# Single f32 products in place of split ones for attention, shift and k/v, with new order lists

## The chip, the cores and the metric

One Trainium2 chip, eight of its cores, each running the same program on its own part of the data. The time is the device time of the slowest core in microseconds, as the median of several executions. The cores don't talk to each other.

## The reference

Two layers over x of shape (4, 512, 256), all in float32; every step is followed by a residual sum and a layer norm without gain.

```
energy = x^T x per batch; attention = softmax(energy); out = x attention^T
x = LN(x + out)
x = LN(x + relu(x Wup + bup + x A B) Wdown + bdown + ...)      # Wup, Wdown 4-bit, 64 to a scale; adapters of rank 16
x_shift = (roll(x, -256 tokens) W_shift^T) * g + x * (1 - g)   # g = sigmoid(gate)
k, v = LN(x_shift) * gamma + beta, times W_key^T, W_value^T     # 64 states
state_t = state_(t-1) * exp(time_decay) + exp(-exp(time_first) * sigmoid(k_t)) * v_t
x = LN(x + states W_output^T)
x = LN(x + top-2 mixture of 8 experts (256-128-256, gelu) + shared expert (256-256-256))
```

## The kernel before

A core takes one batch row of 512 tokens as four token tiles of 128 (s = 0 to 3) and delivers 256 of them. The early steps are done for all four tiles, the last layer norm and the expert part for two. Everything stays in SBUF; the products go through eight PSUM banks (T, U, D, M, two each).

Products are done as three passes in the reduced type fp32r: each operand is split into a high part, copied by ScalarE, and a low part, which VectorE (or GpSimd for weights) subtracts; the passes are high times high, high times low, low times high. The function `three` issues them. The energy product, the turns through the identity, the scan's output product `outp` and a few small ones are plain f32 matmuls; one of those leaves two records in the trace.

Each step of the kernel has a name with a tile number. Four written-out lists, `ORDER["PE"]`, `["ACT"]`, `["DVE"]` and `["POOL"]`, give the order in which each engine issues its steps; steps on different engines are tied by semaphores only. Each engine works its list strictly in order. The names that matter here:

- `xT`, `PT`, `x1T`, `y2T`, `y3T`, `x3T`: turns. TensorE turns a tile into a T or M bank (line 830, for PT 824), ScalarE copies the high part (422), VectorE subtracts the low part (571). Semaphores turn_ps, turn_hi and turn_lo count all of them in order.
- `fold`, `lora`, `fold_high` (473), `fold_low` (612), `deq` (597): a chunk of the 4-bit weights is scaled, turned, the adapter product added and the sum split.
- `attn.s`: x times attention for tile s, then `ln_sum.n`, `ln_aggr.n` (623, 628), `ln_eps.n` (634, VectorE), `ln_rstd.n` (401, GpSimd) and `ln_apply.n` (640): layer norm n.
- `up.n` and `down.n`: the feed-forward, sixteen steps for two halves of the tokens. `up` waits for the low part of the step before the last one.
- `y2`, `keep` (653), `keep_scale` (503 on ScalarE, 659 on VectorE), `shift.s`, `y3`: residual, the share of x that is kept, the shifted product. Then `kv.h` for a half h, `rbc` (998), `kvn` (717), `kv_tanh`, `kv_exp`, `wkv` (723), `scan` (738), `x2_own` (674), `outp` (1006). `l1_fold` and `centre` make the shift and k/v weights.
- `moe.p.m`: the split of two blocks of the expert up (m = 0) or down (m = 1) weights, high part on ScalarE (459), low part on GpSimd (394, some 1.3 us each). `l1_split` splits the shift, k/v and gate weights the same way.
- `warm` and `hold`: matmuls of zeros on idle banks (837).
- `eup`, `edown`, `logits`, `gT`, `gbc`: the expert part, run by TensorE from 82 us on.

In the kernel before, the steps around the scan stand so in the two lists:

```
PE   ... shift.3 rbc.0 shift.2 kv.0 y3T.3 y3T.2 warm.3.4 kv.1 rbc.1 resid.4.0 warm.0.4 warm.0.4 resid.4.1 outp.0 outp.1 warm.0.7 x3T.0 ...
POOL ... ln_rstd.3.0 ln_rstd.2.1 l1_split.2 moe.2.1 ln_rstd.3.1 moe.3.0 moe.3.1 moe.4.0 b2_split ln_rstd.4.0 ...
```

Of the kernel before, what the change touches and what calls it, by code (L numbers as in the profile page):

```python
# [26 lines left out]
P = 128  # L27
# [34 lines left out]
        y3T.0 down.13 down_last.0 down_last.1 y2T.2 y2T.3 kv_consts shift.3 rbc.0 shift.2 kv.0 y3T.3 y3T.2 warm.3.4 kv.1 rbc.1
        resid.4.0 warm.0.4 warm.0.4 resid.4.1 outp.0 outp.1 warm.0.7 x3T.0 x3T.1 resid.5.0 logits.0 eup_high.0 logits.1 eup.0
        resid.5.1 eup.1 eup.2 eup.3 eup.4 edown.0 gT eup.5 edown.1 eup.6 gbc.0 gbc.1 gbc.2 eup.7 gbias eup.8 gbc.3 edown.2
        edown.3 eup.9 edown.4 edown.5 edown.6 edown.7 edown_last.0 edown_last.1
    """,
    "ACT": """
        lora_up xT.0 softmax.0 softmax.1 xT.1 soft_scale.0 soft_scale.1 fold_high.0 PT.0 PT.1 fold_high.1 lora_dn x1T.0 x1T.1
        up.0 up.1 fold_high.2 fold_high.3 up.2 xT.2 xT.3 fold_high.4 up.3 up.4 fold_high.5 gate_consts up.5 fold_high.6 moe.0.0
        fold_high.7 up.6 up.7 x1T.2 x1T.3 b2_high up.8 up.9 up.10 moe.0.1 up.11 l1_split.0 y2T.1 up.12 l1_split.1 y2T.0 moe.1.0  # L70
        up.13 keep_scale.0 moe.1.1 up.14 up.15 y3T.1 y3T.0 moe.2.0 moe.2.1 moe.3.0 y2T.2 y2T.3 moe.3.1 moe.4.0 l1_split.2
        moe.4.1 keep_scale.2 y3T.3 y3T.2 kv_copy.0 kv_tanh.0 kv_copy.1 kv_exp.0 kv_tanh.1 kv_exp.1 gelu_table x3T.0 x3T.1 eup.0
        eparts.0 eup.1 gating eup.2 eup.3 eparts.1 eup.4 gT eup.5 eup.6 eparts.2 eparts.3 eup.7 eup.8 eparts.4 eparts.5
# [5 lines left out]
        x1T.1 lora_dn deq.3 up.0 up.1 fold_low.2 deq.4 up.2 fold_low.3 xT.2 xT.3 fold_low.4 up.3 deq.6 deq.5 up.4 ln_sum.1.2
        ln_sum.1.3 ln_aggr.1.2 ln_aggr.1.3 ln_eps.1.1 fold_low.5 ln_apply.1.2 deq.7 ln_apply.1.3 up.5 fold_low.6 fold_low.7  # L80
        up.6 up.7 x1T.2 x1T.3 l1_fold y2.0 y2.1 up.8 up.9 centre ln_sum.2.0 up.10 up.11 ln_aggr.2.0 ln_sum.2.1 ln_aggr.2.1
        y2T.1 ln_eps.2.0 up.12 keep.1 y2T.0 keep.0 keep_scale.1 up.13 y3.1 y3.0 ln_sum.3.0 ln_sum.3.1 up.14 up.15 ln_aggr.3.0
        ln_aggr.3.1 y3T.0 ln_eps.3.0 y3T.1 y2.2 y2.3 ln_sum.2.2 ln_sum.2.3 y2T.2 ln_aggr.2.3 ln_aggr.2.2 y2T.3 ln_eps.2.1
        keep.2 keep.3 kv_consts keep_scale.3 y3.3 y3.2 ln_sum.3.3 ln_sum.3.2 ln_aggr.3.3 y3T.3 ln_aggr.3.2 y3T.2 ln_eps.3.1
        kvn.0 x2_own.1 kvn.1 wkv.0 scan.0 x2_own.3 wkv.1 scan.1 ln_sum.4.0 ln_aggr.4.0 ln_sum.4.1 ln_eps.4.0 ln_aggr.4.1
        ln_eps.4.1 ln_apply.4.0 ln_apply.4.1 x3T.0 x3T.1 gating eparts.0 gates gates_write eparts.1 egate.2 egate.3 egate.4
        eparts.2 eparts.3 egate.5 eparts.4 egate.6 eparts.5 egate.7 egate.8 eparts.6 egate.9 eparts.7 eparts.8 eparts.9
# [1083 lines left out]
```

## Time and profile before

| | |
|---|---|
| median of 3 runs | 106.56 us (106.25 to 107.06) |
| the profiled execution | 106.5 us |
| its span, slowest core (core 0) | 105.0 us |
| spans of the eight cores | 102.2 to 105.0 us |
| mean granted TensorE clock, core 0 | 0.939 of full speed |
| TensorE matmul busy | 85.8 us (82%), 557 records |
| VectorE busy | 67.8 us (65%), 180 instructions |
| ScalarE busy | 54.3 us (52%), 122 instructions |
| GpSimd busy | 29.6 us (28%), 42 instructions |

The profile is of one execution, on its slowest core. The span is from the first to the last instruction; the time has some 1.5 us around it. The shares are means over the span; the stretches of the kernel have different limits, so they are read one by one from the timeline and the chain of waits. Times in a timeline are in microseconds from the span's start.

### The profile page before, as it was taken

What the parts mean: (1) busy time and instruction counts of PE and PEld (TensorE: products, weight loads), DVE (VectorE), ACT (ScalarE), POOL (GpSimd) and SP (SyncE); (2) the same over time, 40 slices, a digit from 0 to 9 for tenths busy, and PEclk for the clock granted to TensorE, in tenths of its full rate; (3) what the DMA queues carried; (4) which work ended last, traced back from release to release, by engine and by line L of the source; (5) the groups of instructions that cost most, each with busy time, mean ns of one, the idle gap of its engine ahead of it and who ended that gap; (6) DMA issues with size and microseconds to landing.
All of it is one profiled execution on the core that took longest, in us unless ns stands there. A gap on an engine that the chain in (4) does not pass through costs nothing.

```text
span 105.0 us, 2193 instructions; the slowest of 8 cores (102.2 to 105.0 us)
## 1 busy us (share of the span) xinstructions
PE 85.8 (82%) x557; PEld 71.4 (68%) x557; DVE 67.8 (65%) x180; ACT 54.3 (52%) x122; POOL 29.6 (28%) x42
## 2 busy tenths in 40 slices
PE   4959299458969699999999984893599999999920
PEld 1428187327959599999999784551336999889910
DVE  5102988579797682867798898968563371448471
ACT  4007886526863574956997792575002166465200
POOL 6300000200000209300599946299234000000040
PEclk9999957999999999999999999999855899999995
DMA  1999999300000000570000000000000000000003
GB/s 50 204 166 265 309 415 403 109 0 0 6 3 0 0 0 6 187 312 0 9 0 0 0 0 6 0 6 3 0 0 0 0 0 0 0 6 0 0 0 100
DMA packets 1954, 6.74 MB, mean 64 GB/s; under 512 B 237, under 2 KB 647, under 8 KB 1671
## 3 DMA queue, kind: packets, MB, share of 16 engines
q1 hardware_dynamic: 1943, 6.61, 20.1%
q8 instruction: 5, 0.08, 0.4%
q14 instruction: 6, 0.05, 0.1%
HBM read 6.34 MB, written 0.26 MB: 63 GB/s over the span
## 4 chain that ended last, share of the span: by engine, by line
PE 61%; DVE 16%; issue 8%; DMA 5%; ACT 3%; POOL 1%; SPq 1%; DVEq 1%; ACTq 0%; POOLq 0%
PE D L808 18%; PE U L808 9%; PE U L1050 8%; DMA cols<-d_cols 5%; PE U L837 4%; PE T L830 4%; PE M L808 3%; PE D L862 3%; PE M L848 2%; DVE mdn_hi L606 2%; DVE stage_q L597 2%; PE D L1006 2%; DVE prob L723 2%; DVE states L738 1%; PE U L862 1%
## 5 line engine op out<-in xcount | busy, mean ns | idle before, releaser
L401 POOL TENSOR_TENSOR rstd<-veps,mhalf 128x2 f32<-128x2 f32 (+1 forms) x10 | 6.7, 673 | 60.4 <-DVE veps L634 60.4
L837 PE MATMUL U<-zeros 128*128 128x512 bf16 x29 | 10.1, 508 | 1.5 <-DVE zeros L559 1.5
L486 ACT ACTIVATE r_hi<-U,cols 128x256 fp32r<-128x256 f32 x16 | 7.6, 476 | 6.3 <-PE U L808 6.3
L808 PE MATMUL U<-x1T_hi,up_w_hi 128*128 128x256 f32 x32 | 9.6, 300 | 1.2 <-DVE x1T_lo L571 1.2
L685 DVE TENSOR_TENSOR r_lo<-U,r_hi 128x256 fp32r<-128x256 f32 x16 | 6.8, 422 | 3.9 <-ACT U L487 3.0
L808 PE MATMUL D<-dn_w_hi,r_hi 128*128 128x256 f32 x32 | 9.2, 288 | 0.0
L808 PE MATMUL D<-dn_w_lo,r_hi 128*128 128x256 f32 x32 | 9.0, 282 | 0.0
L808 PE MATMUL D<-dn_w_hi,r_lo 128*128 128x256 f32 x32 | 9.0, 282 | 0.0
L808 PE MATMUL U<-x1T_lo,up_w_hi 128*128 128x256 f32 x32 | 9.0, 282 | 0.0
L808 PE MATMUL U<-x1T_hi,up_w_lo 128*128 128x256 f32 x32 | 9.0, 282 | 0.0
L467 ACT ACTIVATE mdn_hi<-late 16x1280 fp32r<-16x1280 f32 (+2 forms) x6 | 5.5, 912 | 6.2 <-DMA late<-d_lora 6.1
L606 DVE TENSOR_TENSOR mdn_hi<-late,mdn_hi 16x1024 fp32r<-16x1024 f32 (+1 forms) x4 | 3.3, 816 | 7.0 <-ACT mdn_hi L467 6.9
L539 ACT ACTIVATE stage_s<-U,cols 128x256 f32<-128x256 f32 x10 | 4.8, 477 | 5.8 <-PE U L1050 5.6
L837 PEld LDWEIGHTS U<-zeros 128*128 128x128 bf16 x29 | 3.3, 120 | 6.5 <-issue 5.1
L394 POOL TENSOR_TENSOR mup_lo<-stage_s,mup_hi 128x512 fp32r<-128x512 f32 x5 | 6.6, 1316 | 2.8 <-ACT mup_hi L459 2.8
L830 PE MATMUL T<-cols,x 128*128 128x128 f32 x28 | 5.3, 299 | 2.5 <-DVE x L666 1.3
L808 PEld LDWEIGHTS U<-x1T_hi,up_w_hi 128*128 128x128 f32 x32 | 6.1, 189 | 1.7 <-issue 1.7
L487 ACT ACTIVATE U<-U,cols 128x256 f32<-128x256 f32 x16 | 7.2, 448 | 0.0
L830 PEld LDWEIGHTS T<-cols,x 128*128 128x128 f32 x28 | 3.6, 153 | 4.7 <-issue 4.6
L394 POOL TENSOR_TENSOR mdn_lo<-stage_q,mdn_hi 128x512 fp32r<-128x512 f32 x5 | 6.4, 1279 | 0.0
L808 PEld LDWEIGHTS D<-dn_w_lo,r_hi 128*128 128x128 f32 x32 | 6.1, 191 | 0.0
L808 PEld LDWEIGHTS D<-dn_w_hi,r_hi 128*128 128x128 f32 x32 | 6.1, 191 | 0.0
(187 smaller groups left out, 265.3 us busy)
## 6 DMA issues: line engine op xcount, KB each, us to landing
stage_q<-d_q SPq DMA_DIRECT2D x4, 512.0 KB, 9.6
stage_s<-d_moe_up SPq DMA_DIRECT2D x1, 1280.0 KB, 13.7
stage_q<-d_moe_dn SPq DMA_DIRECT2D x1, 1280.0 KB, 6.6
l<-d_l SPq DMA_DIRECT2D x1, 520.0 KB, 11.1
x<-d_x SPq DMA_DIRECT2D x2, 256.0 KB, 2.9
rows<-d_rows SPq DMA_DIRECT2D x1, 256.0 KB, 10.6
d_out<-x1res SPq DMA_DIRECT2D x2, 128.0 KB, 1.8
late<-d_lora SPq DMA_DIRECT2D x1, 160.0 KB, 5.9
```

The lines of the kernel that those rows point to most:

```text
L394: g.tensor_tensor(hl[1][at], raw[at], f32(hl[0][at]), ALU.subtract).then_inc(moe_lo, 1)
L401: g.tensor_tensor(rstd[n][:, at], veps[n][:, at], mhalf[:, 0:at.stop - at.start], ALU.pow).then_inc(ln_r[n], 1)
L467: a.activation(stack[rows_at, at], lora[:, at], ACT.Copy).then_inc(lora_hi[m], 1)
L486: a.activation(r_hi[r][:], hidden, ACT.Relu, bias=bias).then_inc(hid_hi, 1)
L487: a.activation(hidden, hidden, ACT.Relu, bias=bias).then_inc(hid_r, 1)
L539: a.activation(m_act[u], Ub[u % 2][:, 0:HALF], ACT.Gelu, bias=cols[:, C_B1 + u:C_B1 + u + 1]).then_inc(mhid_r, 1)
L606: v.tensor_tensor(stack[rows_at, at], lora[:, at], f32(stack[K_HI, at]), ALU.subtract).then_inc(lora_lo[m], 1)
L685: v.tensor_tensor(r_lo[r][:], Ub[n % 2][:, 0:HALF], f32(r_hi[r][:]), ALU.subtract).then_inc(hid_lo, 1)
L808: op = mm(dst, w_hl[w][cols_at], m_hl[m][rows_at], start=first and i == 0, stop=last and i == 2, skip_group_check=True)
L830: op = nc.tensor.transpose(turn_bank(name, s)[:, t * P:(t + 1) * P], src[:, t * P:(t + 1) * P], ident)
L837: mm(idle_banks[n][:], zeros[:, 0, :], zeros[:].to_broadcast((P, 4, P)), start=True, stop=True, skip_group_check=True)
L1050: op = mm(Ub[u % 2][:, 0:HALF], mup_hl[w][:, u, t, :], x3T_hl[part][:, t, :], start=part == 0 and t == 0 and w == 0, stop=part == 1 and t ...
```

## The change

- Attention, shift and k/v products become single f32 matmuls. xT, PT, y2T and y3T are kept as f32 tiles, copied by ScalarE, with no low parts; only x1T and x3T stay split. The weights of shift and k/v are used as they are (`shr`, `kvg`), so `l1_split` is left for the gate weights alone (`gw_split`). y3T and x3T get tiles of their own.
- The products wait for turn_hi instead of turn_lo. `turned_low` counts the split turns only.
- moe_hi and moe_lo are a semaphore each for up and down weights; `eup_high` and `edown_slot` wait for the pair of blocks that they use, and ScalarE's `eup.0` for all up parts.
- `pace(event, count)` is new: it waits for an event of the scan's chain and issues warm matmuls.
- All four lists are new. The moe up parts move ahead, the down parts too.

```diff
-        xT.2 xT.3 up.3 fold.4 lora.4 attn.2 up.4 down.0 down.1 attn.3 fold.5 lora.5 up.5 fold.6 lora.6 up.6 down.2 down.3
+        xT.3 up.3 fold.4 lora.4 attn.2 attn.3 up.4 down.0 fold.5 lora.5 up.5 down.1 fold.6 lora.6 up.6 down.2 down.3
...
-        warm.0.8 energy.0 xT.0 energy.1 energy.2 energy.3 xT.1 fold.0 lora.0 PT.0 PT.1 fold.1 lora.1 attn.0 attn.1 fold.2
+        warm.0.8 energy.0 xT.0 energy.1 energy.2 energy.3 fold.0 xT.1 lora.0 PT.0 PT.1 fold.1 lora.1 attn.0 attn.1 fold.2
...
-        resid.4.0 warm.0.4 warm.0.4 resid.4.1 outp.0 outp.1 warm.0.7 x3T.0 x3T.1 resid.5.0 logits.0 eup_high.0
+        resid.4.0 resid.4.1 pace.0.3 pace.1.3 pace.2.3 outp.0 outp.1 warm.0.7 x3T.0 x3T.1 resid.5.0 logits.0 eup_high.0
... ScalarE, from fold_high.2 on
+        fold_high.2 fold_high.3 xT.2 up.2 moe.0.0 xT.3 fold_high.4 up.3 up.4 fold_high.5 moe.1.0 gate_consts moe.2.0
+        fold_high.6 up.5 moe.3.0 up.6 moe.4.0 up.7 fold_high.7 x1T.2 x1T.3 up.8 up.9 b2_high up.10 up.11 gw_split moe.0.1 y2T.1
+        moe.1.1 y2T.0 up.12 up.13 moe.2.1 keep_scale.0 moe.3.1 up.14 up.15 moe.4.1 y3T.1 y3T.0 y2T.2 y2T.3 keep_scale.2 y3T.3
... VectorE, first norm and scan
+        fold_low.0 ln_sum.1.0 fold_low.1 ln_aggr.1.0 ln_sum.1.1 deq.2 ln_aggr.1.1 ln_eps.1.0
+        kvn.0 x2_own.1 x2_own.3 kvn.1 wkv.0 scan.0 wkv.1 scan.1
... GpSimd
+        consts ln_rstd.1.0 moe.0.0 with_bias.0 ln_rstd.1.1 moe.1.0 with_bias.1 gate_consts moe.2.0 moe.3.0 moe.4.0 with_bias.2
+        with_bias.3 moe.0.1 ln_rstd.2.0 gw_split moe.1.1 moe.2.1 b2_split ln_rstd.3.0 moe.3.1 moe.4.1 ln_rstd.2.1 ln_rstd.3.1
+        ln_rstd.4.0 ln_rstd.4.1 ln_rstd.5.0 ln_rstd.5.1
...
+            def pace(event, count):
+                pe.wait_ge((kvn_done, kv_t, kv_e, wkv_done, scan_done)[event], (2, 2, 2, 2, 1)[event])
+                warm(0, count)
...
-                pe.wait_ge(turn_lo, max(turned("PT", 1), turned("xT", s)))
+                pe.wait_ge(turn_hi, max(turned("PT", 0), turned("PT", 1), turned("xT", s)))
...
-                    op = three(presum(1, s), xT_hl, PT_hl, (slice(None), j, tok(s)), (slice(None), j, slice(None)),
-                               j == 0, j == DT - 1)
+                    op = mm(presum(1, s), xT[:, j, tok(s)], PT[:, j, :], start=j == 0, stop=j == DT - 1, skip_group_check=True)
...
-                pe.wait_ge(l1_lo, 1)
-                pe.wait_ge(turn_lo, turned("y2T", s ^ 1))
+                pe.wait_ge(turn_hi, turned("y2T", s ^ 1))
-                    op = three(presum(3, s), y2T_hl, sh_hl, (slice(None), t, tok(s ^ 1)), (slice(None), t, slice(None)),
-                               t == 0, t == DT - 1)
+                    op = mm(presum(3, s), y2T[:, t, tok(s ^ 1)], shr[:, t, :], start=t == 0, stop=t == DT - 1, skip_group_check=True)
...
-                    op = three(Db[h][:, 0:HALF], kv_hl, y3T_hl, (slice(None), t, slice(None)), (slice(None), t, half(h)),
-                               t == 0, t == DT - 1)
+                    op = mm(Db[h][:, 0:HALF], kvg[:, t, :], y3T[:, t, half(h)], start=t == 0, stop=t == DT - 1, skip_group_check=True)
...
-                if u == 0:
-                    pe.wait_ge(moe_lo, NU)
+                pe.wait_ge(moe_lo[0], u // 2 + 1)
```

## Rows read from the trace of the kernel before

**Rows 1.** The page's second part: TensorE's granted clock in 40 slices of the span.

```profile
PEclk9999957999999999999999999999855899999995
```

**Rows 2.** Timeline of TensorE, 28 to 60 us: start, duration, engine, operation, idle before.

```profile
30.31 0.35 PE L808 MATMUL M<-PT_hi,xT_hi 128*128 128x256 f32 x1 [0.80 <-DVE xT_lo L571]
...
36.88 0.63 PE L862 MATMUL D<-cols,stage_q 128*128 128x128 f32 x4 [1.14 <-DVE dn_w_lo L612]
```

**Rows 3.** Chain of waits: start, duration, what. Attention 3, then a mean of shift weights.

```profile
33.64 0.71 PE M L808 x6
...
46.05 0.43 PE M L954 x2
```

**Rows 4.** Groups of VectorE instructions by form: busy, mean ns, idle before.

```profile
L571 DVE TENSOR_TENSOR xT_lo<-T,xT_hi 128x256 fp32r<-128x256 f32 x8 | 3.2, 415 | 0.0
```

**Rows 5.** Timeline of VectorE, 12 to 20 us: fold_low.1 before ln_sum.1.0.

```profile
17.30 0.69 DVE L612 TENSOR_TENSOR up_w_lo<-U,up_w_hi 128x512 fp32r<-128x512 f32 x1 [0.47 <-ACT up_w_hi L473]
```

**Rows 6.** The page's sixth part: transfers with KB and us from issue to landing.

```profile
stage_s<-d_moe_up SPq DMA_DIRECT2D x1, 1280.0 KB, 13.7
```

**Rows 7.** Timeline of all engines, 58 to 71 us: the norms 3 and 2.

```profile
58.54 0.52 DVE L634 TENSOR_SCALAR veps<-mv 128x2 f32<-128x2 f32 x1
...
61.44 0.42 DVE L571 TENSOR_TENSOR xT_lo<-T,xT_hi 128x256 fp32r<-128x256 f32 x1
...
62.43 0.85 POOL L401 TENSOR_TENSOR rstd<-veps,mhalf 128x2 f32<-128x2 f32 x1 [1.49 <-DVE veps L634]
```

**Rows 8.** Timeline, 62 to 75 us: VectorE passes and GpSimd's low parts.

```profile
63.38 1.46 DVE L659 TENSOR_SCALAR late<-late,rstd 128x256 f32<-128x256 f32 x1 [0.46 <-POOL rstd L401]
63.42 1.27 POOL L394 TENSOR_TENSOR mdn_lo<-stage_q,mdn_hi 128x512 fp32r<-128x512 f32 x1
...
69.49 1.27 POOL L394 TENSOR_TENSOR mdn_lo<-stage_q,mdn_hi 128x512 fp32r<-128x512 f32 x1
69.57 1.46 DVE L723 SCALAR_TENSOR_TENSOR prob<-kvn,kvc,x 64x256 f32<-64x256 f32 x1
...
70.71 1.45 POOL L394 TENSOR_TENSOR mup_lo<-stage_s,mup_hi 128x512 fp32r<-128x512 f32 x1
...
71.20 1.23 DVE L738 TENSOR_TENSOR_SCAN states<-decay,prob 64x128 f32<-64x128 f32 x1 [0.17 <-DVE prob L723]
...
72.36 0.49 DVE L674 TENSOR_SCALAR late<-late,mv,rstd 128x256 f32<-128x256 f32 x1
72.78 0.47 DVE L723 SCALAR_TENSOR_TENSOR prob<-kvn,kvc,x 64x256 f32<-64x256 f32 x1
...
73.42 1.42 DVE L738 TENSOR_TENSOR_SCAN states<-decay,states,prob 64x384 f32<-64x384 f32 x1 [0.17 <-DVE prob L723]
```

**Rows 9.** Timeline, 58 to 71 us: the start of kv.1.

```profile
67.54 0.36 PE L808 MATMUL D<-x1T_hi,kv_w_hi 128*128 128x256 f32 x1 [0.30 <-DVE x1T_lo L571]
```

**Rows 10.** Timeline of VectorE, 28 to 60 us: the longest idle spot.

```profile
41.38 0.69 DVE L612 TENSOR_TENSOR dn_w_lo<-D,dn_w_hi 128x512 fp32r<-128x512 f32 x1 [2.14 <-ACT dn_w_hi L473]
```

**Rows 11.** Timeline, 71 to 90 us: outp, warm matmuls, apply, eup_high.0.

```profile
74.99 1.96 PE L1006 MATMUL D<-l,states 64*128 64x256 f32 x4 [1.21 <-DVE states L738]
...
76.89 3.17 PE L837 MATMUL U<-zeros 128*128 128x512 bf16 x7
...
78.36 1.07 DVE L640 TENSOR_SCALAR x<-D,mv,rstd 128x256 f32<-128x256 f32 x2 [0.33 <-POOL rstd L401]
...
82.09 0.36 PE L1050 MATMUL U<-PT_hi,mup_hi 128*128 128x256 f32 x1
```

**Rows 12.** Timeline, three idle spots of TensorE, and busy time and clock of one microsecond.

```profile
13.04 0.63 PE L862 MATMUL U<-cols,stage_q 128*128 128x128 f32 x4 [1.98 <-DVE stage_q L597]
...
65.58 0.80 PE L830 MATMUL T<-cols,x 128*128 128x128 f32 x4 [1.33 <-DVE x L666]
...
73.11 0.67 PE L904 MATMUL D<-late,cols 128*128 128x256 f32 x2 [1.82 <-DVE late L674]
...
75.00:76.00 1.00, 1.00 (x3) 0.81 (x4) 0.00 (x0) 0.00 (x0) 0.00 (x0) 0.54 0.00 0
```

More of the change, by code:

```diff
@@ L62 @@
[L62 to L65, printed above, removed]
+        warm.0.8 energy.0 xT.0 energy.1 energy.2 energy.3 fold.0 xT.1 lora.0 PT.0 PT.1 fold.1 lora.1 attn.0 attn.1 fold.2
@@ new lines @@
+        hold.6 x1T.0 x1T.1 xT.2 up.0 up.1 lora.2 fold.3 lora.3 up.2 xT.3 up.3 fold.4 lora.4 attn.2 attn.3 up.4 down.0 fold.5
+        lora.5 up.5 down.1 fold.6 lora.6 up.6 down.2 down.3 fold.7 up.7 lora.7 down.4 down.5 x1T.2 x1T.3 down.6 down.7 up.8
+        up.9 centre y2T.1 up.10 down.8 up.11 y2T.0 down.9 down.10 up.12 up.13 down.11 shift.0 shift.1 up.14 up.15 y3T.1 down.12
+        y3T.0 down.13 down_last.0 down_last.1 kv_consts y2T.2 y2T.3 shift.3 rbc.0 shift.2 kv.0 y3T.3 y3T.2 warm.3.4 kv.1 rbc.1
@@ L66 @@
+        resid.4.0 resid.4.1 pace.0.3 pace.1.3 pace.2.3 outp.0 outp.1 warm.0.7 x3T.0 x3T.1 resid.5.0 logits.0 eup_high.0
+        logits.1 eup.0 resid.5.1 eup.1 eup.2 eup.3 eup.4 edown.0 gT eup.5 edown.1 gbc.0 eup.6 gbc.1 gbc.2 eup.7 eup.8 gbc.3
+        edown.2 gbias eup.9 edown.3 edown.4 edown.5 edown.6 edown.7 edown_last.0 edown_last.1
     """,
     "ACT": """
-        lora_up xT.0 softmax.0 softmax.1 xT.1 soft_scale.0 soft_scale.1 fold_high.0 PT.0 PT.1 fold_high.1 lora_dn x1T.0 x1T.1
-        up.0 up.1 fold_high.2 fold_high.3 up.2 xT.2 xT.3 fold_high.4 up.3 up.4 fold_high.5 gate_consts up.5 fold_high.6 moe.0.0
@@ L70 @@
[L70 to L73, printed above, removed]
@@ L75 @@
+        y3T.2 kv_copy.0 kv_tanh.0 kv_copy.1 kv_exp.0 kv_tanh.1 kv_exp.1 gelu_table x3T.0 x3T.1 eup.0 eparts.0 eup.1 eup.2
+        gating eup.3 eparts.1 eup.4 gT eup.5 eup.6 eparts.2 eparts.3 eup.7 eup.8 eparts.4 eparts.5 eparts.6 eup.9 eparts.7
+        eparts.8 eparts.9
     """,
     "DVE": """
-        lora_up softmax.0 softmax.1 deq.0 soft_recip.0 xT.0 soft_recip.1 soft_scale.0 soft_scale.1 deq.1 xT.1 PT.0 PT.1
-        fold_low.0 fold_low.1 ln_sum.1.0 ln_aggr.1.0 ln_sum.1.1 deq.2 ln_aggr.1.1 ln_eps.1.0 ln_apply.1.0 ln_apply.1.1 x1T.0
@@ L79 @@
[L79 to L87, printed above, removed]
@@ new lines @@
+        y2.1 up.8 up.9 ln_sum.2.0 centre ln_aggr.2.0 up.10 ln_sum.2.1 up.11 keep.0 ln_aggr.2.1 ln_eps.2.0 keep.1 up.12 up.13
+        keep_scale.1 y3.1 y3.0 ln_sum.3.0 ln_sum.3.1 up.14 up.15 ln_aggr.3.0 ln_aggr.3.1 ln_eps.3.0 y2.2 y2.3 ln_sum.2.2
+        ln_sum.2.3 ln_aggr.2.2 ln_aggr.2.3 ln_eps.2.1 keep.3 kv_consts keep.2 keep_scale.3 y3.3 y3.2 ln_sum.3.3 ln_sum.3.2
+        ln_aggr.3.3 ln_aggr.3.2 ln_eps.3.1 kvn.0 x2_own.1 x2_own.3 kvn.1 wkv.0 scan.0 wkv.1 scan.1 ln_sum.4.0 ln_aggr.4.0
+        ln_sum.4.1 ln_eps.4.0 ln_aggr.4.1 ln_eps.4.1 ln_apply.4.0 ln_apply.4.1 x3T.0 x3T.1 gating gates eparts.0 gates_write
@@ L105, with split_turns @@
 TURN_NO = {s: n for n, s in enumerate(s for s in steps("PE") if s[0] in TURNS)}
+def split_turns(upto):
+    return sum(s[0] in SPLIT and n <= upto for s, n in TURN_NO.items())
 def run(engine, ops):
@@ L202, in build_program @@
         kvr = l1[:, W_KV:W_WO].rearrange("p (t s) -> p t s", t=DT)
-        sh_hl = pair("shift_w", [P, DT, D])
         kvg = sb("kvg", [P, DT, P])
-        kv_hl = pair("kv_w", [P, DT, P])
+        gate_w = l1[:, W_GW:N_L1].rearrange("p (t e) -> p t e", t=DT)
         gw_parts = sb("gate_w", [P, DT, 2 * E], F32R)
@@ L213, in build_program @@
         mean_w = sb("mean_w", [P, P])
-        y3T_hl = x1T_hl
+        y3T = sb("y3T", [P, DT, T])
         states = sb("states", [P, T])
         x3 = sb("x3", [P, 2, D])
-        x3T_hl = PT_hl
+        x3T_hl = pair("x3T", [P, DT, HALF])
         b2 = sb("b2", [GR, D])
@@ L1085, in _ @@
             run("PE", {**{n: (lambda s, n=n: turn(n, s)) for n in TURNS},
-                 "warm": warm, "hold": hold, "energy": energy, "lora": lora_step, "fold": fold, "attn": attn, "resid": resid, "up": up, "down": down,
+                 "warm": warm, "hold": hold, "pace": pace, "energy": energy, "lora": lora_step, "fold": fold, "attn": attn, "resid": resid, "up": up, "down": down,
                  "down_last": down_last, "centre": centre, "kv_consts": kv_consts, "shift": shift, "kv": kv, "rbc": rbc,
```

96 lines of the change are left out of this document (50 added, 46 removed).

## The prediction

> **What bounds the kernel now.** I read the page first: TensorE is busy 82% of the span (the table above), and its clock row falls to half at two places, near 13 to 17 us and near 75 to 82 us [rows 1]. The chain of waits, read next in order of time, says what rules each stretch. Up to 23.6 us it hops between landings, softmax, layer norm and TensorE. From 23.6 to 59.7 us it is TensorE, with two idle spots, 0.80 us for the low part of xT and 1.14 us for the low part of a folded weight [rows 2]. From 59.7 to 75.0 us it is VectorE and its partners, with TensorE mostly waiting. From there to 82 us it is TensorE at 1.2 GHz, and from 82 to 99.7 us TensorE at 2.4 GHz with no hole. So a cheaper matmul or a freed VectorE counts only where that stretch waits for it, and I sum by stretch, on core 0, the longest. Its profiled execution took 106.5 us: 105.0 of span and 1.5 around it. The median shown is 106.56, so both agree within 0.1.
>
> **The products.** Three split matmuls start 0.12 us apart, so a pair of contraction steps takes 0.71; one f32 matmul of 256 columns takes 0.43 [rows 3]. One f32 product instead of three split ones thus costs 0.43 against 0.36: dearer by 0.07, 0.28 for four. Twenty are replaced (8 attention, 8 shift, 4 k/v), +1.4 us of TensorE work in all, of which only those in dense stretches count. The Trainium skill ("FP8 and Floating Point Precision", TensorE Precision Notes) calls true FP32 four passes; taken as four of the 0.12 steps each product would be 0.48, and the twenty together 1.0 us dearer than in my sum. The row of this trace shows 0.43, and I keep the row.
>
> **The low parts.** Fourteen VectorE subtractions go: 12 of xT, y2T and y3T, two of PT, each 0.42 [rows 4], 5.9 us. Most lie beside TensorE work and are worth nothing. They pay where a product or a layer norm waits for them. The low parts of shift_w and kv_w, with the ScalarE copies they are taken from, lie under dense TensorE work: nothing by themselves, but they leave room on the GpSimd queue, which counts below.
>
> **Stretch A, to 20 us.** Attention 0 starts when TensorE is through the fold and adapter products, not when PT's low part is there, so losing that part gains nothing. The new list puts turn xT.1 (0.22 at full clock, 0.44 at half) between fold.0 and lora.0, ahead of PT. And fold_low.1 (0.69), which was done before the first statistics, now stands behind the first of them and ahead of the layer norm [rows 5]. ScalarE gets to fold_high.0 only after PT. I follow the queues: attention 0 ends near 17.9, statistics, fold_low.1, statistics, deq.2, so the norm is ready 0.45 later. Bounds: -0.1 if the queue's earlier softmax steps (xT.0's low part no longer stands between the two reciprocals) cover it, +0.9 if both items land in full. Term +0.45.
>
> **Stretch B, to up.8 (44.5 us).** attn.2 now waits for ScalarE's copy only: its 0.80 goes. attn.3 and down.0 stand ahead of fold.5, and down.1 behind up.5, so 0.72 more work lies between fold.5 and fold.6 and fold.5 is issued sooner: of the 1.14 about 0.1 is left. But ScalarE's queue now holds four moe copies (0.63 each) and gate_consts (1.3) in the stretch of up.5, up.6, up.7 and fold_high.6 and .7. Followed one by one, fold_high.7 ends near 41.0 and its low part near 41.8, where TensorE wants down.6 at 41.3: a new hole of 0.55. Refilling the pipe after a hole (the first matmul shows 0.35, not 0.28) gives 0.2. Four dearer products: +0.28. Term -0.80 - 1.04 + 0.55 - 0.2 + 0.28 = -1.2; bounds -1.8 (no new hole) and 0 (the ScalarE hole reaches 1.75). The copies wait for the landing of d_moe_up, issued at 8.0 and 13.7 us under way [rows 6], so landed by 21.7; they now stand at 28.7 instead of 38.3, still 7 us late enough.
>
> **Stretch C, to 59.7 us.** Dense, four shift products +0.28. A bound of +0.8 for the queue shifts of the GpSimd parts.
>
> **Stretch D, to outp (75.0 us).** This pays most. (1) The two low parts of y2T stand between the y2 statistics and veps (issued 0.33 apart): -0.64. But moe.3.1 and moe.4.1 (1.27 each) now stand ahead of ln_rstd.2.1 on GpSimd, behind ln_rstd.3.0, whose veps comes at 58.5 to 59.1. So they end near 62, and rstd starts at about 62.2 instead of 62.43 [rows 7]. I take -0.2, bounds -0.64 and +0.6. (2) keep_scale.3, a VectorE pass over 128x256, took 1.46: it starts within 0.04 us of a GpSimd moe low part and ends just after it. A pass of the same shape took 0.49 with GpSimd quiet for most of it [rows 8]. In the new list no moe part follows this rstd: -1.0. TensorE then becomes the one that is late: y2T at 60.1, shift.3, rbc.0, shift.2 and kv.0 end near 64.2, so y3T.2 is turned at 64.55 instead of 65.95: -1.4 for (1) and (2) together. (3) kv.1 waited 0.30 for y3T's last low part [rows 9]; it starts after ScalarE's copy, and kv_copy, kv_tanh and kv_exp follow in turn: wkv.0 starts another 0.2 earlier. (4) wkv.0 took 1.46, the second 0.47; scan.0 took 1.23 for 128 columns, where scan.1 takes 1.42 for 384, or 0.5 by share. Both lie under GpSimd's last moe parts and end 0.27 after one of them [rows 8]; all eight cores show it. With those parts done by 62: -1.0 and -0.7. (5) x2_own.3 (0.49) stood between scan.0 and wkv.1; it moves ahead of kvn.1, whose wait for rbc.1 covers it: -0.4. Term -1.4 - 0.2 - 1.0 - 0.7 - 0.4 = -3.7; bounds -4.3 and -2.0 (if half the overlap stays).
>
> The Trainium skill ("SBUF — State Buffer", Who interferes with whom) states that VectorE operations with two SBUF inputs or in a two-port mode and a GpSimd operation that reads SBUF exclude each other for a whole instruction, whoever starts first. The trace agrees by those same end times. By the same rule the change also harms: the five up parts move to 29 to 43 us, beside deq.5 to deq.7 (0.68 each), l1_fold and the keep passes. That stands among the rivals.
>
> From rows alone: VectorE is idle 2.14 us ahead of a folded low part at 41.4 [rows 10], so a blocked pass or two are covered there; for more I add +0.3, bounds 0 and +1.5.
>
> **Stretch E, outp to eup_high.0 (82.09 us).** The four outp records took 1.96 at the lower clock, 0.86 at the higher; the warm matmuls behind them took 3.17 and held x3T to 80.06, though the two apply passes that feed it took 1.07 from 78.36, so its first input was there at 78.9 [rows 11]. The clock fell near 75 us, after TensorE had been idle 1.82 and 1.21 us with 0.67 of work between, and near 13 us, after 1.98 idle; the idle 1.33 ahead of 65.6 brought no fall [rows 12], on no core. The change issues resid.4.1 early and three groups of three warm matmuls (0.64 each) at kvn, tanh and exp, which come about 0.65 apart. That leaves one hole of about 1.5 us under scan.1. I take it that the clock holds. Then outp to eup_high.0: 0.9 to the second outp, 2.5 for statistics, rstd and apply as before (76.95 to 79.43), 0.3 to turn, 0.6 to copy, 0.25 of logits: 4.7 instead of 7.1. Term -2.3; bound 0 if it falls.
>
> **Stretch F.** TensorE work is the same, holes there were none; gating stays ahead of its users: 0, bounds 0.3 either way. pace's waits queue nothing but outp, which needs scan.1 in any case. The new moe_lo waits are met by 43 and 62 us.
>
> **Sum.** +0.45 - 1.2 + 0.28 - 3.7 + 0.3 - 2.3 = -6.2. 106.5 - 6.2 = 100.3 us.
>
> **Rivals.** (a) The clock falls under scan.1 or during outp on at least one core, and the time is that of the slowest. For it: the hole is longer than any that left the clock alone, and all eight cores have to come through it. Against: the warm groups ahead of it. Term E is lost: 100.3 + 2.3 = 102.6. Chance 0.25. (b) GpSimd is the new bound: moe.3.1 and moe.4.1 end late and rstd2.1 with them. Each half microsecond is paid in full up to y3T; at bound values of B, C and D(1), +1.4: 101.7. Chance 0.1. (c) Slower: the early up parts block VectorE. Ten of its passes there read SBUF only (three deq, four l1_fold, two keep, one keep_scale), each dearer by up to 1.46 - 0.47 = 1.0. In place of my 0.3, six of them with no cover bring the time back to 106.0, seven to 107.0, eight to 108.0; it decides from the seventh on, and I price it at eight. Against it: VectorE's idle time there. Chance 0.04. (d) The overlap is a coincidence, the passes stay as long as before and the clock falls: of D only 1.6 remains (without keep_scale.3's share, (4) and half of (5)), so 100.3 + 2.3 + 2.1 = 104.7, and 105.9 if B's gain is gone too. Chance 0.08; its top half is within 1% of no change. The forecast itself (98.9 to 101.3) has 0.53.
>
> A comparison of this kernel can tell about 1% from nothing. Range 98.9 to 102.9: the low end is B and D at their better bounds, the high end takes in (a). Faster 0.92, same 0.04, slower 0.04.
>
> **What would show it.** Right: keep_scale.3 and wkv.0 under 0.6, scan.0 near 0.5, no moe part on GpSimd after 62; no half clock between 70 and 85; no 0.80 idle ahead of attn.2; veps of the first norm some 0.4 later. Wrong: half clock under outp, GpSimd's moe parts still running when rstd2.1 is wanted, holes ahead of down.6 above 1 us, or VectorE passes over 1 us between 29 and 55 us.

## The result and the profile after

The changed kernel takes 100.87 us (100.78 to 101.4, 5 runs), against 106.25 (105.54 to 107.06, 5 runs) of the kernel before beside it. The ratio is 0.9515, 95% interval 0.9463 to 0.9566, so 5.2 us less by the ratio. The ratio compares only executions in which neither half of the chip (cores 0 to 3, 4 to 7) ran over 1% longer at a lower clock, three of the five here, so it is not the quotient of the two medians; the profiled execution is one of the other two. The forecast was 100.3 us with a range of 98.9 to 102.9, and faster. Its profiled execution took 100.86 us, with a span of 99.3 on the slowest core, core 6.

The page after, busy time and the clock row, for [rows 1]:

```profile
PE 83.9 (84%) x538; PEld 69.2 (70%) x538; DVE 62.4 (63%) x166; ACT 52.7 (53%) x120; POOL 27.7 (28%) x40
...
PEclk9999995899999999999999999999999999999999
```

TensorE lost 19 records and 1.9 us of busy time, though the twenty products are dearer: records at half clock last longer (the output product 1.96 before, 1.10 now). VectorE lost 14 instructions and 5.4 us. The half clock near 75 to 82 us is gone. The one near 13 to 17 us is still there.

The timeline of TensorE after (start, duration, engine, operation, idle before), for [rows 2], [rows 9], [rows 11] and [rows 12]:

```profile
42.07 0.36 PE L812 MATMUL D<-dn_w_hi,r_hi 128*128 128x256 f32 x1 [0.35 <-DVE dn_w_lo L616]
...
45.70 0.67 PE L964 MATMUL M<-l,mean_w 128*128 128x256 f32 x2 [0.52 <-DVE kvg L714]
...
68.03 0.67 PE L914 MATMUL D<-late,cols 128*128 128x256 f32 x2 [0.38 <-DVE kvn L721]
68.54 2.10 PE L843 MATMUL U<-zeros 128*128 128x512 bf16 x9
71.08 1.10 PE L1013 MATMUL D<-l,states 64*128 64x256 f32 x4 [0.44 <-DVE states L742]
...
74.46 0.92 PE L836 MATMUL T<-cols,x 128*128 128x128 f32 x4 [0.67 <-DVE x L644]
...
76.23 0.36 PE L1057 MATMUL U<-x3T_hi,mup_hi 128*128 128x256 f32 x1
```

The holes of 0.80 and 1.14 us are gone, and 0.35 (the forecast hole ahead of down.6) and 0.52 (ahead of centre, not forecast) have come. The output product starts after 0.44 us of idle time, at full clock.

VectorE and GpSimd after, for [rows 7] and [rows 8]:

```profile
42.76 2.30 DVE L712 TENSOR_TENSOR l<-l,g_bc 128x256 f32<-128x256 f32 x2
...
62.86 0.35 DVE L663 TENSOR_SCALAR late<-late,rstd 128x256 f32<-128x256 f32 x1
...
67.87 0.47 DVE L727 SCALAR_TENSOR_TENSOR prob<-kvn,kvc,x 64x256 f32<-64x256 f32 x1
68.52 0.42 DVE L742 TENSOR_TENSOR_SCAN states<-decay,prob 64x128 f32<-64x128 f32 x1 [0.17 <-DVE prob L727]
69.27 0.47 DVE L727 SCALAR_TENSOR_TENSOR prob<-kvn,kvc,x 64x256 f32<-64x256 f32 x1 [0.34 <-ACT x L523]
69.92 1.01 DVE L742 TENSOR_TENSOR_SCAN states<-decay,states,prob 64x384 f32<-64x384 f32 x1 [0.18 <-DVE prob L727]
```

```profile
39.26 3.78 POOL L397 TENSOR_TENSOR mup_lo<-stage_s,mup_hi 128x512 fp32r<-128x512 f32 x3
43.01 1.42 POOL L410 TENSOR_TENSOR x1res<-x,rows 128x256 f32<-128x256 f32 x2
...
59.30 2.49 POOL L397 TENSOR_TENSOR mdn_lo<-stage_q,mdn_hi 128x512 fp32r<-128x512 f32 x2
61.96 0.79 POOL L404 TENSOR_TENSOR rstd<-veps,mhalf 128x2 f32<-128x2 f32 x1 [0.17 <-DVE veps L638]
```

GpSimd has no low part left after 61.8 us, and the four steps under the scan are short. At 42.8 us the new order does harm: two passes of `l1_fold` take 2.30 us together, one of them 1.96, under GpSimd's early up parts and bias sums.

One reading of the trace made the rest of this study easy. From veps of the first norm (its variance plus epsilon, the last VectorE step ahead of rstd) to the start of the last TensorE record the changed kernel takes 74.56 to 74.62 us on every one of its eight cores. All that differs from core to core lies ahead of veps (17.8 to 19.9 us): landings and the early half clock. So a change can be read from stretches of one core to a few hundredths, where the time itself scatters by half a per cent. The last stretch is an exception where the clock falls late: it is 23.64 to 25.08 us on the cores of the kernel before, 23.08 to 24.98 with the new products in the old lists and 23.84 to 25.41 without pace, so there the table shows one core among unequal ones. This table gives them for the core on the page of each run, from four marks: veps of norm 1, centre's first matmul, outp, the last matmul record.

| kernel | time, us | ratio to before (95%) | veps to centre | centre to outp | outp to last |
|---|---|---|---|---|---|
| before | 106.25 | | 26.14 | 29.10 | 25.08 |
| changed | 100.87 | 0.9515 (0.9463 to 0.9566) | 25.76 | 25.38 | 23.42 |
| new products, old lists | 106.33 | 0.9992 (0.9951 to 1.0033) | 26.38 | 28.71 | 24.98 |
| split products, new lists | 105.19 | 0.9881 (0.9838 to 0.9923) | 26.68 | 28.07 | 23.48 |
| GpSimd's last parts late | 103.64 | 0.9726 (0.9689 to 0.9764) | 25.76 | 27.02 | 23.44 |
| no pace | 103.06 | 0.9659 (0.9613 to 0.9705) | 25.78 | 25.39 | 25.41 |
| l1_fold freed | 100.75 | 0.9472 (0.9448 to 0.9495) | 25.07 | 25.29 | 23.43 |
| + last fold ahead | 100.13 | 0.9439 (0.9413 to 0.9466) | 24.54 | 25.30 | 23.43 |
| + warm start | 98.81 | 0.9305 (0.9269 to 0.9341) | 24.63 | 25.30 | 23.43 |
| + old expert order | 98.48 | 0.9262 (0.9222 to 0.9303) | 24.63 | 25.31 | 23.06 |
| old start order | 101.23 | 0.9539 (0.9501 to 0.9577) | 25.80 | 25.37 | 23.44 |
| plain warm matmuls | 101.28 | 0.9548 (0.9516 to 0.9581) | 25.77 | 25.37 | 23.42 |
| new ScalarE and GpSimd lists | 105.02 | 0.9888 (0.9841 to 0.9935) | 28.60 | 26.58 | 23.06 |
| + scan part | 104.84 | 0.9854 (0.9799 to 0.9909) | 28.61 | 26.60 | 23.06 |

### The profile page after: what moved, and what is told of

The parts are those of the page before. It is cut to its first block, busy times and chain, and to the rows that moved or that the text cites. A ratio compares the mean times of both kernels' runs of the same rounds, so it can differ in the third digit from the quotient of the medians.

```text
span 99.3 us, 2161 instructions; the slowest of 8 cores (97.2 to 99.3 us)
## 1 busy us (share of the span) xinstructions
PE 83.9 (84%) x538; PEld 69.2 (70%) x538; DVE 62.4 (63%) x166; ACT 52.7 (53%) x120; POOL 27.7 (28%) x40
## 4 chain that ended last, share of the span: by engine, by line
PE 53%; DVE 15%; issue 11%; DMA 8%; ACT 6%; SPq 2%; POOL 1%; DVEq 1%; ACTq 0%; POOLq 0%
PE D L812 15%; PE U L1057 8%; DMA stage_q<-d_q 8%; PE U L812 7%; PE M L985 4%; PE T L836 3%; DVE stage_q L601 3%; PE D L873 2%; PE M L899 2%; DVE mdn_hi L610 2%; PE U L873 2%; DVE l L712 1%; DVE stats L627 1%; PE U L843 1%; DVE x1T_lo L575 1%
## 5 line engine op out<-in xcount | busy, mean ns | idle before, releaser
L843 PE MATMUL U<-zeros 128*128 128x512 bf16 x30 | 8.5, 433 | 1.5 <-DVE zeros L565 1.5
L812 PEld LDWEIGHTS U<-x1T_lo,up_w_hi 128*128 128x128 f32 x32 | 6.1, 191 | 0.0
```

Source lines behind the costliest of these rows:

```text
L812: op = mm(dst, w_hl[w][cols_at], m_hl[m][rows_at], start=first and i == 0, stop=last and i == 2, skip_group_check=True)
L843: mm(idle_banks[n][:], zeros[:, 0, :], zeros[:].to_broadcast((P, 4, P)), start=True, stop=True, skip_group_check=True)
```

## The experiments

### New products in the old lists

The changed kernel with the four lists of the kernel before, without the low parts that no longer exist:

```diff
 ORDER["DVE"], ORDER["POOL"]: as before
- xT.*  PT.*  y2T.*  y3T.*  (DVE)    l1_split.0  l1_split.1  (ACT, POOL)
- l1_split.2
+ gw_split
```

> The new products and f32 turned tiles with the step lists of the kernel before, from which only the steps that no longer exist are taken out. Theory (the lists carry the gain, by taking GpSimd's moe parts out of the scan's chain): the split copies, wkv.0 and scan.0 still run beside moe parts at 1.2 to 1.5 us, half clock near 75 us stays; what is left is the lost waits for low parts (0.8 at attention 2, some 0.6 at y2T, some 0.5 at y3T) less 0.5 for dearer products: 104.5 to 105.5 us. Rival (the freed VectorE work carries the gain): 101 to 103 us.

Measured: 106.33, ratio 0.9992. Both expectations missed: the new products alone give nothing. TensorE's timeline of this run, core 4:

```profile
30.50 0.36 PE L813 MATMUL U<-x1T_hi,up_w_hi 128*128 128x256 f32 x1 [0.87 <-DVE up_w_lo L617]
...
36.26 0.63 PE L874 MATMUL D<-cols,stage_q 128*128 128x128 f32 x4 [1.13 <-DVE dn_w_lo L617]
...
56.34 0.36 PE L813 MATMUL U<-x1T_hi,up_w_hi 128*128 128x256 f32 x1 [1.00 <-DVE r_lo L690]
```

The 0.80 that waited for xT_lo became 0.87 that waits for the folded weight behind it, the 1.14 stayed, and a new wait of 1.00 stands at 56 us. And the scan still lies under GpSimd:

```profile
69.68 1.45 POOL L398 TENSOR_TENSOR mup_lo<-stage_s,mup_hi 128x512 fp32r<-128x512 f32 x1
```

```profile
70.17 1.23 DVE L743 TENSOR_TENSOR_SCAN states<-decay,prob 64x128 f32<-64x128 f32 x1 [0.17 <-DVE prob L728]
...
72.39 1.42 DVE L743 TENSOR_TENSOR_SCAN states<-decay,states,prob 64x384 f32<-64x384 f32 x1 [0.17 <-DVE prob L728]
```

### Split products in the new lists

The kernel before with the new lists, its low parts put back at places of my choice, and plain warm matmuls for pace:

```diff
+ ACT, POOL:  l1_split.0 moe.0.1 ... l1_split.1 ... l1_split.2
+ DVE:  ... up.2 xT.2 ... fold_low.4 xT.3 ... up.11 y2T.1 ... keep.1 y2T.0 ... ln_sum.2.3 y2T.2 ... ln_aggr.2.3 y2T.3 ...
```

> The opposite half: split products with their low parts as before, in the new step lists (the low parts set behind the steps they followed before, nine warm matmuls in place of the paced ones, l1_split.0 and .1 at the GpSimd places of moe.0.1 and gw_split). Theory (lists carry the gain): no moe part after norm 2 of the second half, wkv.0 0.5, scan.0 0.4, full clock through outp: 101.8 to 103 us. Rival (the products carry it): 104.5 us or more. Both halves' gains should add up to 5.4 us within 1 us; if they add up to clearly less, each needs the other.

Measured: 105.19, ratio 0.9881. The theory missed here as well: the lists alone give 1.3 of the 5.2. TensorE's timeline of this run, core 6 (y2T shares the tile of xT, so the trace calls its low part xT_lo):

```profile
56.60 0.36 PE L812 MATMUL M<-shift_w_hi,xT_hi 128*128 128x256 f32 x1 [1.28 <-DVE xT_lo L575]
...
64.07 0.36 PE L812 MATMUL M<-shift_w_hi,xT_hi 128*128 128x256 f32 x1 [0.61 <-DVE xT_lo L575]
```

The scan is short and the clock full (outp to last 23.48), but the shift products wait for low parts of y2T, 1.28 and 0.61 us, and attention for xT's, 0.45 and 0.67. The two halves give 0 and 1.3 apart and 5.2 together: each closes waits that the other leaves open. How much better other places of the low parts would do wasn't tried, so the 1.3 is what these places give and no bound on what new lists can do for split products.

### GpSimd's last parts late

```diff
-moe.1.1 moe.2.1 b2_split ln_rstd.3.0 moe.3.1 moe.4.1 ln_rstd.2.1 ln_rstd.3.1
+moe.1.1 ln_rstd.3.0 ln_rstd.2.1 moe.2.1 ln_rstd.3.1 moe.3.1 moe.4.1 b2_split
```

> The changed kernel with one edit in the GpSimd list: moe.2.1 behind ln_rstd.2.1, moe.3.1, moe.4.1 and b2_split behind ln_rstd.3.1, as in the kernel before. Theory (the overlap with GpSimd is the cost): keep_scale.3 from 0.35 back to 1.4, x2_own and wkv.0 or scan.0 held up to 1.3, scan.1 from 1.0 to 1.4; the time rises by 2.0 to 3.5 us, to 103 to 104.4. Rival (coincidence, the passes are long for another reason): unchanged within 0.4 us, even faster by 0.3 since rstd 2.1 no longer waits for GpSimd.

Measured: 103.64, ratio 0.9726: 2.2 above the changed kernel by the ratios, inside the theory's 2.0 to 3.5. Centre to outp is 1.6 longer; the other two stretches agree, so the remaining 0.6 lies ahead of veps, where the edit changes nothing. VectorE and GpSimd of this run, core 5:

```profile
63.78 1.28 DVE L664 TENSOR_SCALAR late<-late,rstd 128x256 f32<-128x256 f32 x1
...
67.95 1.68 DVE L679 TENSOR_SCALAR late<-late,mv,rstd 128x256 f32<-128x256 f32 x2
69.89 1.15 DVE L728 SCALAR_TENSOR_TENSOR prob<-kvn,kvc,x 64x256 f32<-64x256 f32 x1
...
71.21 0.44 DVE L743 TENSOR_TENSOR_SCAN states<-decay,prob 64x128 f32<-64x128 f32 x1 [0.17 <-DVE prob L728]
...
72.20 1.31 DVE L743 TENSOR_TENSOR_SCAN states<-decay,states,prob 64x384 f32<-64x384 f32 x1 [0.17 <-DVE prob L728]
```

```profile
63.64 1.27 POOL L398 TENSOR_TENSOR mdn_lo<-stage_q,mdn_hi 128x512 fp32r<-128x512 f32 x1
...
68.06 2.69 POOL L398 TENSOR_TENSOR mdn_lo<-stage_q,mdn_hi 128x512 fp32r<-128x512 f32 x2
70.74 1.09 POOL L389 TENSOR_SCALAR b_m<-b_hi,cols 26x256 f32<-26x256 f32 x1
71.98 0.71 POOL L391 TENSOR_TENSOR b_parts<-b,b_m 26x256 fp32r<-26x256 f32 x1
```

Nothing was changed but GpSimd's order, and each of these VectorE passes that a GpSimd subtraction overlaps is long again: 1.28 for 0.35, 1.68 for 0.72 and 1.15 for 0.47 under the low parts of moe, and 1.31 for 1.01 (scan.1) under the last pass of b2_split, `b_parts`. The overlap is a cause, no coincidence. But not every GpSimd instruction holds VectorE up: scan.0 lies wholly under `b_m`, a GpSimd TENSOR_SCALAR on 26 partitions, and takes 0.44 us, against 0.42 with GpSimd idle; on all eight cores it is so. The Trainium skill ("SBUF — State Buffer", Who interferes with whom) describes this as an exclusive lock held for a whole instruction. The trace agrees for the subtractions; for `b_m`, as far as GpSimd's rough spans tell, the 0.44 stands against it, and why is not shown.

### No pace

```diff
-resid.4.1 pace.0.3 pace.1.3 pace.2.3 outp.0
+resid.4.1 outp.0
```

> The changed kernel without the nine paced warm matmuls ahead of outp. Theory (they hold the clock): TensorE idle some 2.5 us under the scan, half clock under outp and warm on most cores, outp 1.96, x3T held; the time rises by 1.5 to 2.5 us. Rival (the shorter scan chain alone keeps the clock): unchanged within 0.4 us.

Measured: 103.06, ratio 0.9659. The page and TensorE's timeline of this run, core 1:

```profile
PEclk9999966999999999999999999999555999999999
```

```profile
71.59 2.03 PE L1014 MATMUL D<-l,states 64*128 64x256 f32 x4 [2.38 <-DVE states L743]
```

Without the nine warm matmuls TensorE idles 2.38 us ahead of outp on every core. On cores 1 and 2 outp itself is at half clock (2.03 and 2.04 us for 1.10), and outp to last is 25.41 and 25.33 for 23.42. On the other six the clock falls during outp or within 1.5 us of its start, and the same stretch is 23.84 to 23.97. On all eight the time from outp to x3T's turn is longer (3.7 to 4.9 us) than in the changed kernel (3.4).

### l1_fold freed, and the last fold ahead

```diff
-POOL moe.3.0 moe.4.0 with_bias.2 with_bias.3 moe.0.1
+POOL moe.3.0 with_bias.2 with_bias.3 moe.4.0 moe.0.1
+                if s == 2:                      # with_bias
+                    pool.wait_ge(l1_made, 2 * DT)
```

> The changed kernel with GpSimd's moe.4.0 moved behind the two biases of tiles 2 and 3, and the first of these made to wait until l1_fold is done; nothing else. Theory: the early moe up part blocks l1_fold (two passes 2.30 us instead of about 0.75), and this is the 0.6 that my stretch C was short. So l1_fold's pair falls to 0.7 to 0.9, the 0.52 hole of TensorE ahead of centre goes, and the time falls by 0.4 to 0.9, to about 100.0 to 100.5. Rival: the next wait (a turn, a GpSimd rstd) takes its place and the time stays within 0.2 of the changed kernel, though the passes are short.

Measured: 100.75, ratio 0.9472. The step of the ratio, 0.45 us, is at the edge of the expectation, and the times alone can't separate it from the changed kernel; the stretch can: veps to centre is 25.07 for 25.76, centre follows up.9 with no hole. This run, core 5:

```profile
43.40 0.75 DVE L715 TENSOR_TENSOR l<-l,g_bc 128x256 f32<-128x256 f32 x2
```

```profile
39.93 2.53 POOL L398 TENSOR_TENSOR mup_lo<-stage_s,mup_hi 128x512 fp32r<-128x512 f32 x2
44.69 1.43 POOL L413 TENSOR_TENSOR x1res<-x,rows 128x256 f32<-128x256 f32 x2 [2.23 <-DVE kvg L717]
```

The pair takes 0.75 for 2.30. GpSimd now stands idle 2.23 us for it, and nobody waits for that.

On top of it:

```diff
-PE  fold.7 up.7 lora.7       ACT  up.6 moe.4.0 up.7 fold_high.7
+PE  fold.7 lora.7 up.7       ACT  up.6 moe.4.0 fold_high.7 up.7
```

> As the run before, and with the last fold taken ahead of the last up step on TensorE (fold.7 lora.7 up.7) and ScalarE (fold_high.7 before up.7). Theory: the 0.35 hole ahead of down.6, which waits for the last folded low part, goes, a further 0.2 to 0.5 less than the run before. Rival: the products behind up.7 wait for its relu instead, so the hole moves and the time is within 0.2 of the run before, or above it.

Measured: 100.13, ratio 0.9439. Veps to centre falls by a further 0.53: the hole of 0.35, and the slow first matmuls behind it. This run, core 5, down.6 with no idle time:

```profile
41.37 0.36 PE L815 MATMUL D<-dn_w_hi,r_hi 128*128 128x256 f32 x1
```

### Old start order, plain warm matmuls

```diff
-PE fold.0 xT.1    ACT ... soft_scale.1 xT.1 PT.0 PT.1 fold_high.0    DVE ln_sum.1.0 fold_low.1
+PE xT.1 fold.0    ACT ... xT.1 soft_scale.0 soft_scale.1 fold_high.0 PT.0 PT.1    DVE fold_low.1 ln_sum.1.0
```

> The changed kernel with the start as before: turn xT.1 ahead of fold.0, ScalarE's xT.1 and fold_high.0 ahead of PT, and VectorE's fold_low.1 ahead of the first statistics. By the prediction these orders cost 0.45, so veps of the first norm should come 0.2 to 0.5 earlier and the time fall by as much, 100.4 to 100.7. By the profile of the changed kernel veps came only 0.19 later than before, and part of that lies under dense work: then the time falls by 0.2 or less. Rival on the other side: PT's copy, late behind xT.1 and fold_high.0, delays attention 0, and the time rises by 0.2 to 0.6.

Measured: 101.23, ratio 0.9539, not told apart from the changed kernel. On a core at full clock fold.0 to veps takes 5.81 us, in the changed kernel 5.83. So the 0.2 to 0.5 that the prediction's term would make of it did not come: the new start order costs 0.02.

```diff
-pace.0.3 pace.1.3 pace.2.3
+warm.0.4 warm.0.5
```

> The changed kernel with the three paced groups replaced by nine warm matmuls in a row without waits, in the same place. In the changed kernel the three groups ran back to back, with no wait between them and a hole of 0.44 ahead of the output product. Theory: it is the count of warm matmuls that keeps the clock, not the waits, so the clock stays at full speed and the time within 0.3 of the changed kernel. Rival: without the waits the nine run earlier, the hole ahead of the output product grows past 1.5, the clock falls on some cores and the time rises by 1.5 to 2.5.

Measured: 101.28, ratio 0.9548; every stretch is that of the changed kernel, and outp starts after the same idle time, here on core 7:

```profile
71.41 1.10 PE L1014 MATMUL D<-l,states 64*128 64x256 f32 x4 [0.43 <-DVE states L743]
```

The nine matmuls hold the clock; that they wait for the scan's events does nothing here, because resid.4.1 ahead of them already waits for the first event and the others are over when their turn comes.

### Warm start

On top of the last fold ahead:

```diff
-energy.3 fold.0
+energy.3 warm.0.8 fold.0
```

> The run with the last fold ahead, and eight warm matmuls between the last energy product and the first fold, where TensorE stood idle for about 2.4 us. What differs between the cores of the changed kernel lies wholly ahead of the first norm, and half of the cores show half clock near 13 to 18 us. Theory: the idle spot brings that fall, the matmuls prevent it: no half clock on any core, attention 0 to veps 3.4 us on all of them, and the time 0.3 to 0.9 less than that run, 99.2 to 99.8. Rival: the fall comes from the idle spot ahead of the first turn (1.1 to 1.4 us) or the warm matmuls push the first fold back; then the half clock stays or the first norm comes no sooner, and the time is within 0.2 or above.

Measured: 98.81, ratio 0.9305. It gains 1.4, where I expected 0.3 to 0.9. No core is at half clock before 20 us, where it was four of eight in the changed kernel and five of eight in the run that this one builds on. The page and TensorE's timeline of this run, core 2:

```profile
PEclk9999999999999999999999999999999999999995
```

```profile
8.89 1.89 PE L846 MATMUL U<-zeros 128*128 128x512 bf16 x8
12.91 0.63 PE L876 MATMUL U<-cols,stage_q 128*128 128x128 f32 x4 [2.13 <-DVE stage_q L604]
```

From fold.0 to veps it is 5.83 us, as on the full-clock cores of the changed kernel. On core 6 of the changed kernel, the slowest, it was 7.27, and on the five cores at half clock of the run with the last fold ahead 6.97 to 7.27. Those 1.1 to 1.4 are the whole gain; I had counted the slow stretch of attention 0 alone. The hole itself is still there (2.13 on this core).

### New ScalarE and GpSimd lists with old TensorE and VectorE ones

```diff
 new products;  ORDER["ACT"], ORDER["POOL"]: of the changed kernel;  ORDER["PE"], ORDER["DVE"]: of the kernel before
```

> New products, with the changed kernel's lists for ScalarE and GpSimd and the old ones for TensorE and VectorE. Theory: the order of GpSimd's low parts is what frees VectorE under the scan; so wkv.0, scan.0, scan.1 and keep_scale.3 are short, worth 2 to 3, while TensorE idles before outp as before and its clock falls, so the time is 103.0 to 104.5. Rival 1: lists that don't match cost as much as they free, 105.5 or more. Rival 2: the clock holds without pace, 101 to 102.5.

Measured: 105.02, ratio 0.9888. Part of each expectation came: the four steps under the scan are short, centre to outp is 2.1 less than with all old lists, and the clock holds through outp without pace. But all that and more is lost ahead of centre, 28.60 for 26.38. TensorE's timeline of this run, core 0:

```profile
38.15 0.63 PE L874 MATMUL D<-cols,stage_q 128*128 128x128 f32 x4 [1.13 <-DVE dn_w_lo L617]
41.93 0.63 PE L874 MATMUL D<-cols,stage_q 128*128 128x128 f32 x4 [0.75 <-DVE dn_w_lo L617]
...
46.22 0.36 PE L813 MATMUL D<-dn_w_hi,r_hi 128*128 128x256 f32 x1 [0.82 <-DVE r_lo L690]
...
75.75 1.10 PE L1014 MATMUL D<-l,states 64*128 64x256 f32 x4 [0.91 <-DVE states L743]
```

TensorE waits for folded weights there. My reading, not tried by itself, is that ScalarE's early moe copies need the earlier folds of the new TensorE list.

On top of it:

```diff
-PE  resid.4.0 warm.0.4 warm.0.4 resid.4.1 outp.0       DVE  x2_own.1 kvn.1 wkv.0 scan.0 x2_own.3 wkv.1
+PE  resid.4.0 resid.4.1 pace.0.3 pace.1.3 pace.2.3 outp.0    DVE  x2_own.1 x2_own.3 kvn.1 wkv.0 scan.0 wkv.1
```

> As the run before, and the part around the scan in the new order: the second residual early and three paced warm groups on TensorE, x2_own.3 ahead of kvn.1 on VectorE. Theory: the clock holds through outp, 2.0 to 2.5 less, and x2_own.3 gives 0.3: 100.7 to 102.2; what is still missing to the changed kernel is the order of TensorE and VectorE ahead of 60 us, 0 to 1.2. Rival: the clock stood already, and this run gains 0.5 or less on the one before.

Measured: 104.84, ratio 0.9854: the rival. The stretches agree to 0.02; neither pace nor the place of x2_own.3 gains anything once GpSimd is out of the way and eight old warm matmuls run there.

### Old expert order

On top of the warm start, TensorE and VectorE in the old order from the first logits on:

```diff
-PE  edown.1 gbc.0 eup.6 gbc.1 gbc.2 eup.7 eup.8 gbc.3 edown.2 gbias eup.9 edown.3
+PE  edown.1 eup.6 gbc.0 gbc.1 gbc.2 eup.7 gbias eup.8 gbc.3 edown.2 edown.3 eup.9
-DVE gating gates eparts.0 ... egate.7 eparts.4 eparts.5 eparts.6 egate.8
+DVE gating eparts.0 gates ... eparts.4 egate.6 eparts.5 egate.7 egate.8 eparts.6
```

> The warm-start run with the expert part in the order of the kernel before on TensorE and VectorE, from the first logits on. The changed kernel takes 18.27 us from the first expert product to the last one, the kernel before 17.98, and the runs with the old lists of those two engines were shorter too. Theory: that order is the 0.3 which my stretch F is short; so first expert product to last one takes 17.9 to 18.0, and the time falls by 0.2 to 0.4 to 98.4 to 98.6. Rival: the difference comes from where the first gate products lie, ahead of that, and nothing changes, 98.7 to 98.9.

Measured: 98.48, ratio 0.9262. First expert product to last record takes 17.91 us for 18.28. It is the fastest kernel here, 2.4 us ahead of the changed one by the medians and 2.7 by the ratios.

## Why the prediction was right, and where it was not

The direction and the size held; single steps missed on both sides and partly cancelled, so part of how near the total came is luck. Marks are those of core 0 before and core 6 after, whose spans differ by 5.7 us, where the sum had 6.2.

**The products.** Four shift products take 1.73 us in the chain of waits of the changed kernel, 0.43 each, as taken from [rows 3]:

```profile
53.42 1.73 PE M L985 x8
```

**A, +0.45: missed.** Veps came 0.19 later, but through landings and clock. From fold.0 to veps at full clock it is 5.83 us for 5.97 before, and the old start order changes 0.02 of that. The turn and fold_low.1 that I priced are covered.

**B, -1.2.** Up.8 starts at 43.58 for 44.45. With A's +0.19 that leaves -1.06. The new hole ahead of down.6 was forecast at 0.55 and is 0.35.

**C with the lock's allowance, +0.58: too small.** The last y2 came 0.18 later than before instead of 0.87 earlier, so +1.05. The step that failed is "a blocked pass or two are covered there". l1_fold is blocked and TensorE is kept waiting 0.52 by it; with l1_fold freed the stretch is 0.69 shorter. So one sign of being wrong that the prediction names, a VectorE pass over 1 us between 29 and 55 us, did appear (1.96). Rival (c) is thus a real mechanism, priced far above what it does. Other passes are long under GpSimd as well (veps 0.99 at 51.6 us, keep_scale.1 0.95 at 54.2); what they cost was not tried.

**D, -3.7: it was -4.09.** wkv.0 gave 0.99 and scan.0 0.81, as forecast. keep_scale.3 fell from 1.46 to 0.35. Two parts were wrong and cancel: the 0.4 for x2_own.3 came to nothing, since wkv.1 now waits 0.34 for ScalarE's exp, and scan.1, which I had taken for undisturbed at 1.42, was blocked as well and takes 1.01. The pass of 0.49 that stood for keep_scale.3's undisturbed length was read wrongly too. GpSimd was not quiet there but in `b_m`, as this row of the kernel before shows:

```profile
72.15 1.02 POOL L385 TENSOR_SCALAR b_m<-b_hi,cols 26x256 f32<-26x256 f32 x1
```

The estimate survived because `b_m` hardly holds VectorE up: x2_own.3 took 0.49 under it and wkv.1 0.47. GpSimd's rstd came at 61.96, a quarter of a microsecond earlier than forecast.

**E, -2.3: it was -1.95.** The clock held, and outp to x3T's turn takes 3.38 us, as in the sum. From there to eup_high.0 it is 1.77, not 1.15: the gate products ahead of it take 0.70 where I took 0.25. I had also foreseen a hole of 1.5 under scan.1; it is 0.44, because the three groups ran back to back. I had them about 0.65 apart, at kvn, tanh and exp; that did not happen and wasn't needed. The gain differs by core: on cores 5 and 6 of the kernel before, outp to last was 23.65 and 23.64, only 0.2 more than the 23.42 now, and on core 0 it was 25.08.

**F, 0.** It was +0.16 in all, with the new expert order costing 0.37 by the last run and the rest, small, the other way.

The rest stands as forecast: no half clock after 20 us on any core, no long VectorE pass after 62 us. Rival (a) did not occur, (b) and (d) are excluded by rstd's time and by the late GpSimd order. Three sums of the prediction do not come out of their own terms: the parts of E add up to 4.55, not 4.7; the bounds of B, C and D(1) that price rival (b) add at least 2.5, not 1.4; and B and D at their better bounds give 99.1, not 98.9. None of them moves the forecast. What I had not seen at all is that the change is no sum of its halves.

## What to carry to other kernels

A pass that is long for its shape and overlaps another engine's instruction may be blocked by it. Here the blocked passes ended after the GpSimd subtraction by their free length less 0.15 to 0.20 us: 0.15 for a pass of 0.35, 0.27 for 0.47, 0.81 for 1.01. Moving that instruction is the test, and where nobody waits it pays without touching the arithmetic; but look at once for what lies under its new place. In this kernel a saving of work and the order written for it had to be priced together, as each alone mostly uncovered the next wait. Where cores differ, find the mark from which they agree and read a change from there; what was ahead of it here was landings and clock, and worth an edit of its own.
